# Part of the last pass's first step moved into the pass before it, with its weights converted in DRAM

**Profiler page.** One profiled execution on the slowest core, in us unless ns is written; L12 is line 12 of the kernel. 1 busy time (PEld: TensorE's weight loads), 2 busy tenths in 40 slices (PEclk: granted clock), 3 DMA queues, 4 the chain that ended last, 5 costly groups with the idle time before them and its releaser, 6 DMA issues.

```text
span 2758.7 us, 47829 instructions; the slowest of 8 cores (2719.6 to 2758.7 us)
## 1 busy us (share of the span) xinstructions
PE 2592.7 (94%) x16352; PEld 1282.2 (46%) x16352; DVE 1300.2 (47%) x2229; ACT 1143.6 (41%) x1859; POOL 604.7 (22%) x1003
## 2 busy tenths in 40 slices
PE   6999999977999998999999996799999999999998
PEld 3445555533444443555555553344444444444443
DVE  1445555556666634677777764223223232323222
ACT  4334454434554634777777773112121212112110
POOL 2122222212555541122222222200001010100000
PEclk8889999988999999999999997899999999999999
DMA  9323343323554535234333427861101010111101
GB/s 190 96 85 102 110 112 108 109 85 107 146 169 145 157 112 123 85 108 123 105 98 106 123 78 137 173 137 42 62 31 62 31 69 28 70 41 69 39 24 46
DMA packets 97594, 264.92 MB, mean 96 GB/s; under 512 B 9680, under 2 KB 40528, under 8 KB 97360
## 3 DMA queue, kind: packets, MB, share of 16 engines
q1 hardware_dynamic: 44016, 151.23, 17.7%
q0 software_dynamic: 53344, 110.64, 16.6%
HBM read 220.41 MB, written 67.11 MB: 104 GB/s over the span
## 4 chain that ended last, share of the span: by engine, by line
PE 81%; POOL 5%; issue 3%; ACT 3%; DMA 3%; DVE 2%; DVEq 2%; POOLq 1%; SPq 0%; ACTq 0%
PE p_pg L1930 24%; PE p_pd L1946 12%; PE p_pj L480 9%; PE p_pj L1424 6%; PE p_pj L501 4%; PE p_pj L582 4%; PE p_pj L1435 4%; PE p_pj L1448 3%; PE p_pj L223 2%; PE p_pj L930 2%; POOL c_xt L318 2%; PE p_pj L957 2%; PE p_ppt L1487 1%; PE p_psc L1477 1%; DMA xmid<-c_xt 1%
## 5 line engine op out<-in xcount | busy, mean ns | idle before, releaser
L1930 PE MATMUL p_pg<-p_xnT,p_wg 128*128 128x512 bf16 x1536 | 364.5, 380 | 24.3 <-ACT p_sl L1878 22.8
L1930 PE MATMUL p_pg<-p_xnT,p_wu 128*128 128x512 bf16 x1536 | 363.4, 379 | 0.0
L1878 ACT ACTIVATE p_sl<-p_pg 128x512 f32<-128x512 f32 x192 | 114.5, 597 | 533.7 <-PE p_pg L1930 533.7
L1895 DVE TENSOR_TENSOR p_hrest<-p_pg,p_sl 128x512 bf16<-128x512 f32 x160 | 110.6, 691 | 400.6 <-PE p_pg L1930 400.6
L186 POOL TENSOR_SCALAR c_ve<-c_mvo 128x1 f32<-128x1 f32 x128 | 54.2, 424 | 1101.6 <-DVE c_mvo L261 1100.9
L1946 PE MATMUL p_pd<-p_wd,p_hrest 128*128 128x512 bf16 x1280 | 286.7, 379 | 0.0
L175 DVE BATCH_NORM_STATS2 c_sti<-c_xl 128x6 f32<-128x512 f32 x252 | 161.0, 681 | 199.6 <-DMA c_xl<-x_in 118.0
L1424 PE MATMUL p_pj<-p_xnT,p_wqkv 128*128 128x512 bf16 x1024 | 240.7, 390 | 14.3 <-ACT p_raw L1585 9.6
L1930 PEld LDWEIGHTS p_pg<-p_xnT,p_wg 128*128 128x128 bf16 x1536 | 150.4, 98 | 207.0 <-issue 26.9
L1930 PEld LDWEIGHTS p_pg<-p_xnT,p_wu 128*128 128x128 bf16 x1536 | 150.5, 98 | 181.9 <-issue 1.3
L186 POOL TENSOR_SCALAR c_ve<-c_mvi 128x1 f32<-128x1 f32 x128 | 51.4, 402 | 779.7 <-DVE c_mvi L180 768.3
(11 more groups left out here) (120 smaller groups left out, 4176.5 us busy)
## 6 DMA issues: line engine op xcount, KB each, us to landing
xmid<-c_xt POOLq DMA_DIRECT2D x96, 512.0 KB, 3.3
c_xl<-xmid SPq DMA_DIRECT2D x96, 512.0 KB, 4.2
c_xt<-xmid SPq DMA_DIRECT2D x96, 512.0 KB, 3.7
c_xt<-x_in SPq DMA_DIRECT2D x34, 512.0 KB, 4.4
p_swp<-p_raw SPq DMA_DIRECT2D x128, 128.0 KB, 3.0
y<-c_xt POOLq DMA_DIRECT2D x32, 512.0 KB, 3.0
c_xl<-x_in SPq DMA_DIRECT2D x30, 512.0 KB, 6.1
p_wqkv<-l1a_wqkvT POOLq DMA_DIRECT2D x6, 1024.0 KB, 12.3
```

The costliest lines, as they stand in the source:

```text
L1878: e.activation(self.silu[hc % 2], self.pg[(2 * hc) % 4], AF.Silu, scale=1.0 / 127.0).then_inc(self.s_sil, 1)
L1895: e.tensor_tensor(self.hact[hc], self.pg[(2 * hc + 1) % 4], self.silu[hc % 2], ALU.mult).then_inc(self.s_ha, 1)
L1930: ins = e.matmul(bank, w[hc // 6][:, o:o + 128], self.xnT[:, c * 512:(c + 1) * 512], start=(c == 0), stop=(c == NCH - 1))
```

**Starting point.**

- median of 3 runs: 2893.86 us (2736.08 to 3116.71)
- the profiled execution: 2760.25 us
- its span on the slowest core (core 7): 2758.7 us
- spans of the 8 cores: 2719.6 to 2758.7 us
- mean granted TensorE clock of the 8 cores: 0.959 to 0.976
- TensorE (PE) busy: 2592.7 us, 94% of the span
- VectorE (DVE), ScalarE (ACT), GpSimd (POOL) busy: 47%, 41%, 22%
- share of the chain that ended last: PE: 81%

**Reference program.**

```python
x = x + _layernorm(_L0_attn_ref(_layernorm(x), ...))
x = x + _layernorm(_L0_ffn_ref(_layernorm(x), ...))
# pass 3: rotary, causal softmax attention in blocks of 256, 16 heads of 64
x = x + _layernorm(_L1_attn_ref(_layernorm(x), L1_attn_Wqkv, L1_attn_Wout))
# pass 4: gated FFN, hidden width 3072, int32 weights times 1/127
x = x + _layernorm(_L1_ffn_ref(_layernorm(x), w_gate, w_up, w_down))

def _L1_ffn_ref(x, w_gate, w_up, w_down):
    wg, wu, wd = (w.astype(x.dtype) / 127.0 for w in (w_gate, w_up, w_down))
    gate = jnp.einsum('bsd,hd->bsh', x, wg)
    up = jnp.einsum('bsd,hd->bsh', x, wu)
    h = jax.nn.silu(gate) * up
    return jnp.einsum('bsh,dh->bsd', h, wd)
```

**Modification.**

- The 12 transfers that turn pass 4's int32 weights into bf16 go from DRAM to DRAM, two in each of the first six stripes of pass 3, into `wg16`, `wu16`, `wd16`. All loads to SBUF then read bf16.
- Chunks 0 to 11 of pass 4's first stripe are computed in pass 3's last stripe: nine in slots that held no dense matmul (3, 6 to 11, 14, 15), three in the tail between the last values, transposes and output projections. They use pass 3's ring of four PSUM banks.
- There silu is made from tanh: `(tanh(g/2) + 1) * g` on VectorE, then times `up/2` (with the factor 1/127).
- Gate and up of chunks 0 to 11 are loaded at the start of pass 3's last stripe, in pieces of 3, 3 and 6 chunks; gate of 12 to 17 right after, up of 12 to 17 after the last scores; 18 to 23 and all down weights after every engine has left pass 3. ScalarE and VectorE no longer wait for that.
- SBUF is laid out anew (`wout`, rotated q and k, `hact`), and the input statistics of the next stripe stand at other chunks of pass 4's first stripe.

```diff
 # L1Attn (pass 3)
+    def slot_fill(s, j):
+        if s + 1 < NSTRIPE or j not in (3, 6, 7, 8, 9, 10, 11, 14, 15):
+            return []
+        return [(3, 6, 7, 8, 9, 10, 11, 14, 15).index(j)]
 # pool
         for s in range(NSTRIPE):
+            if s == NSTRIPE - 1:
+                e.wait_ge(self.s_cv, 16 * 12)
+                e.wait_ge(self.s_mm, self.g_v(s, 3, 1) + 1)
+                e.wait_ge(self.s_rot, 4 * NSTRIPE)
+                for i in range(3):
+                    self.next.pool_w_in(e, i)
+                self.next.pool_w_gate(e, 3)
...
-            if s == NSTRIPE - 1:
-                e.wait_ge(self.s_mm, self.g_v(s, 3, 1) + 1)
-                e.wait_ge(self.s_rot, 4 * NSTRIPE)
-                for b in range(2):
-                    self.next.pool_w_in(e, b)
+            if s < 6:
+                for i in (2 * s, 2 * s + 1):
+                    self.next.pool_convert(e, i, self.s_cv)
             self.pool_params_out(e, 4 * s)
             self.pool_out(e, 4 * s)
+        e.wait_ge(self.s_smm, 16 * NSTRIPE)
+        self.next.pool_w_up(e, 3)
 # pe, and in the same places act and dve
+    def pe_fill(self, e, hc):
+        nx = self.next
+        nx.pe_gate(e, 0, hc, self.ring.take(e, ("g", hc), nx.s_sil, hc + 1))
+        nx.pe_up(e, 0, hc, self.ring.take(e, ("u", hc), nx.s_ha, hc + 1))
...
+                for hc in self.slot_fill(s, j):
+                    self.pe_fill(e, hc)
         n = 16 * NSTRIPE
         self.pe_values(e, n - 2)
         self.pe_probT(e, n - 1)
+        self.pe_fill(e, 9)
         self.pe_values(e, n - 1)
+        self.pe_fill(e, 10)
         for t in (2, 3):
             self.pe_o(e, NSTRIPE - 1, t)
+        self.pe_fill(e, 11)
         for t in (2, 3):
             for eh in range(2):
                 self.pe_w(e, NSTRIPE - 1, t, eh)
+    def act_fill(self, e, hc):
+        nx = self.next
+        e.wait_ge(nx.s_gmm, hc + 1)
+        if hc >= 2:
+            e.wait_ge(nx.s_ha, hc - 1)
+        e.activation(nx.silu[hc % 2], self.ring.bank(("g", hc)), AF.Tanh,
+                     scale=0.5 / 127.0).then_inc(self.s_th, 1)
+    def dve_fill(self, e, hc):
+        nx = self.next
+        sl = nx.silu[hc % 2]
+        e.wait_ge(self.s_th, hc + 1)
+        e.scalar_tensor_tensor(sl, sl, 1.0, self.ring.bank(("g", hc)),
+                               ALU.add, ALU.mult).then_inc(nx.s_sil, 1)
+        e.wait_ge(nx.s_sil, hc + 1)
+        e.wait_ge(nx.s_umm, hc + 1)
+        e.scalar_tensor_tensor(nx.hact[hc], sl, 0.5 / 127.0,
+                               self.ring.bank(("u", hc)),
+                               ALU.mult, ALU.mult).then_inc(nx.s_ha, 1)
 # L1Ffn (pass 4)
+    PIECES = ((0, 384), (384, 768), (768, 1536), (1536, 2304), (2304, 3072))
+    FIRST = 12
+    def pool_convert(self, e, i, sem):
+        w, b = i // 4, i % 4
+        q = ((slice(None), slice(b * 768, b * 768 + 768)) if w < 2 else
+             (slice(b * 768, b * 768 + 768), slice(None)))
+        src = self.cd[("l1f_wgT", "l1f_wuT", "l1f_wdT")[w]]
+        dst = self.cd[("wg16", "wu16", "wd16")[w]]
+        e.dma_start(dst[q], src[q]).then_inc(sem, 16)
...
     def pool(self, e):
         self.st.wait_ended(e, "pool", self.k)
-        for b in range(2, 4):
-            self.pool_w_in(e, b)
+        self.pool_w_in(e, 4)
         for b in range(4):
             self.pool_w_out(e, b)
...
     def act(self, e):
-        self.st.wait_ended(e, "act", self.k)
         for s in range(NSTRIPE):
-            for hc in range(self.NHC):
+            for hc in range(0 if s else self.FIRST, self.NHC):
...
     def dve(self, e):
-        self.st.wait_ended(e, "dve", self.k)
         for s in range(NSTRIPE):
-            for hc in range(self.NHC):
+            for hc in range(0 if s else self.FIRST, self.NHC):
```

More of the change, by code:

```diff
@@ L1182, in __init__ @@
         self.wqkv = sb(P + "_wqkv", [128, NCH * self.W3], BF16)
-        self.wout = sb(P + "_wout", [128, NCH * D], BF16)
         self.cosT = sb(P + "_cos", [128, SEQLEN], BF16)
@@ L1190, in __init__ @@
         self.swp = [sb(P + f"_swp{i}", [128, 2048], BF16) for i in range(2)]
-        self.qrot = [sb(P + f"_qrot{i}", [128, NCH * 512], BF16) for i in range(2)]
-        self.krot = [sb(P + f"_krot{i}", [128, NCH * 512], BF16) for i in range(2)]
+        self.qrot, self.krot = [], []
+        for i in range(2):
+            self.qrot.append(sb(P + f"_qrot{i}", [128, NCH * 512], BF16))
+            self.krot.append(sb(P + f"_krot{i}", [128, NCH * 512], BF16))
+        self.wout = sb(P + "_wout", [128, NCH * D], BF16)
         self.v1 = [sb(P + f"_v{i}", [128, TPS * H * 65], BF16) for i in range(2)]
@@ L1215, in __init__ @@
         self.s_nrm = n("out_normed")
+        self.s_th, self.s_cv = n("tanh"), n("weights_converted")
         self.s_otp, self.s_ofm = n("o_transposed"), n("ofm")
@@ L1264, in order @@
                 yield from (("d", g) for g in self.slot_dense(s, j))
+                for hc in self.slot_fill(s, j):
+                    yield from (("g", hc), ("u", hc))
+        yield from (("g", 9), ("u", 9), ("g", 10), ("u", 10))
         for t in (2, 3):
             yield "o", NSTRIPE - 1, t
+        yield from (("g", 11), ("u", 11))
         for t in (2, 3):
@@ L1280, in slot_tr @@
         return []
+    @staticmethod
+    def slot_fill(s, j):
+        if s + 1 < NSTRIPE or j not in (3, 6, 7, 8, 9, 10, 11, 14, 15):
+            return []
+        return [(3, 6, 7, 8, 9, 10, 11, 14, 15).index(j)]
     def slot_dense(self, s, j):
@@ L1514, in pe_values @@
         ins.then_inc(self.s_omm, 1)
+    def pe_fill(self, e, hc):
+        nx = self.next
+        nx.pe_gate(e, 0, hc, self.ring.take(e, ("g", hc), nx.s_sil, hc + 1))
+        nx.pe_up(e, 0, hc, self.ring.take(e, ("u", hc), nx.s_ha, hc + 1))
     def pe_psum_read(self, e):
+        e.wait_ge(self.next.s_ha, 12)
         e.wait_ge(self.s_ev, self.g_w(NSTRIPE - 1, 3, 1) + 1)
@@ L1669, in act @@
                         self.act_v(e, s + 1, j - 12, eh)
+                for hc in self.slot_fill(s, j):
+                    self.act_fill(e, hc)
         self.act_probT(e, 16 * NSTRIPE - 1)
+        for hc in range(9, 12):
+            self.act_fill(e, hc)
         for t in (2, 3):
@@ L1771, in dve @@
                         self.dve_ofm(e, key[1], key[2])
+                for hc in self.slot_fill(s, j - 1):
+                    self.dve_fill(e, hc)
                 if j in (0, 7, 8) and prv:
@@ L1789, in dve @@
                     self.dve_norm_out(e, 4 * s)
+        self.dve_fill(e, 8)
         self.dve_norm(e, 16 * NSTRIPE - 2)
+        self.dve_stats(e, 4 * NSTRIPE - 3)
+        self.dve_fill(e, 9)
         self.dve_norm(e, 16 * NSTRIPE - 1)
+        self.dve_norm_out(e, 4 * NSTRIPE - 3)
+        self.dve_fill(e, 10)
         for t in (2, 3):
             self.dve_ofm(e, NSTRIPE - 1, t)
-        for n in range(4 * NSTRIPE - 3, 4 * NSTRIPE):
+        self.dve_fill(e, 11)
+        for n in range(4 * NSTRIPE - 2, 4 * NSTRIPE):
             self.dve_stats(e, n)
@@ L1803, in __init__ @@
         self.NHC = HID // 128
-        self.wg = [sb(P + f"_wg{i}", [128, NCH * 768], BF16) for i in range(4)]
-        self.wu = [sb(P + f"_wu{i}", [128, NCH * 768], BF16) for i in range(4)]
+        self.wg, self.wu = [], []
+        for i in range(4):
+            self.wg.append(sb(P + f"_wg{i}", [128, NCH * 768], BF16))
+            self.wu.append(sb(P + f"_wu{i}", [128, NCH * 768], BF16))
         self.wd = [sb(P + f"_wd{i}", [128, 6 * D], BF16) for i in range(4)]
@@ L1809, in __init__ @@
         self.xnT = sb(P + "_xnT", [128, NCH * 512], BF16)
[L1810 to L1813, removed]
+        hact = sb(P + "_hact", [128, self.NHC * 512], BF16)
+        self.hact = [hact[:, c * 512:(c + 1) * 512] for c in range(self.NHC)]
         self.silu = [sb(P + f"_sl{i}", [128, 512], F32) for i in range(2)]
@@ L1820, in __init__ @@
         self.s_sil, self.s_ha = n("silu"), n("hact")
-        self.s_wg = [n(f"wg{i}") for i in range(4)]
-        self.s_wu = [n(f"wu{i}") for i in range(4)]
+        self.s_wg = [n(f"wg{i}") for i in range(5)]
+        self.s_wu = [n(f"wu{i}") for i in range(5)]
         self.s_wd = [n(f"wd{i}") for i in range(4)]
@@ L1839, in sp, with pool_w_piece, pool_w_gate, pool_w_up @@
                 self.sp_x_again(e, 4 * s + t)
[L1841 to L1846, removed]
+    PIECES = ((0, 384), (384, 768), (768, 1536), (1536, 2304), (2304, 3072))
[7 more added lines that the diff above has]
+        e.dma_start(dst[q], src[q]).then_inc(sem, 16)
+    def pool_w_piece(self, e, i, ws, dram, sems):
+        c0, c1 = self.PIECES[i]
+        b = c0 // 768
+        self.pool_load(e, ws[b].rearrange("p (c h) -> p c h", c=NCH)[
+            :, :, c0 - b * 768:c1 - b * 768], self.cd[dram], slice(c0, c1), sems[i])
+    def pool_w_gate(self, e, i):
+        self.pool_w_piece(e, i, self.wg, "wg16", self.s_wg)
+    def pool_w_up(self, e, i):
+        self.pool_w_piece(e, i, self.wu, "wu16", self.s_wu)
+    def pool_w_in(self, e, i):
```

(47 more changed lines are left out.)

**Effect.** Change in run time: -0.58%.

The changed kernel took 2726.34 us (median of 7 runs, lowest 2718.06), the kernel before 2740.8 us in the same comparison (lowest 2736.08). The ratio is 0.9942, with a 95% interval of 0.9924 to 0.9961: faster by 0.6%, some 16 us. In both kernels some executions were disturbed by a lower clock on one die; the ratio leaves them out.

The account below looks back on a forecast made before the run. TensorE was taken to bound the kernel nearly everywhere. The down phase 37 us sooner, less 3 us for late swaps and stores, gave 34 us: from 2745 to 2711 us, 8 times in 10 between 2680 and 2750.

Parts of the forecast that it names:

- the passes' meeting: From pass 3's last stripe into pass 4: moving 12 chunks starts the down phase near 1785 us, 37 us sooner.
- the price of the conversions: In six stripes of pass 3: added DMA work, at a DMA share of 0.30, charged 3 us.
- 3.45 us for each moved chunk: Pass 4's up phase: two products back to back cost about 3.45 us; 12 moved chunks remove 41 us.
- nine fuller slots: Pass 3's last stripe: slots with dense work last 5.3 us against 3.5 to 4.1, adding about 11 us.
- a wait of about 8 us for weights: Pass 4, chunk 18: waits about 8 us for weights issued after GpSimd has left pass 3, near 1746 us.
- The clock: Pass 3's last stripe: mean clock 0.69 before, should now stay full.
- The last down weights: After pass 3: transfers estimated at 6 to 7 us each, the last down quarter landing near 1786 us.
- strongest way to a loss: Six stripes: conversions hold back stores and SyncE's swaps, TensorE stalls some 12 us each, kernel near 2780 us; over 2% slower: 0.07.

**Why the size was off though the direction was right.**

- **What was forecast.** The forecast was a gain of 34 us, 2711 us; measured were 16 us by the ratio, 2726.34 us, inside the stated range of 2680 to 2750. The kernel got faster, as forecast, and the mechanism at the passes' meeting was right; the price of the conversions was not.
- **The meeting of the passes: right.** The forecast moved pass 4's first down phase 37 us forward by counting 3.45 us for each moved chunk, 11 us for nine fuller slots, and a wait of about 8 us for weights that are issued only after GpSimd has left pass 3. Measured from the start of pass 3's last stripe, the down phase came 41.2 us sooner (192.0 to 150.8 us). The clock helped, though it did not stay full as forecast: its mean in the last stripe rose from 0.69 to 0.93. The weight wait was 9.43 us. That the down phase was forecast near 1785 us and found at 1785.48, and the load behind the wait at 1746 and at 1746.17, is luck: the forecast counted from a core that began pass 3's stripes at 1087.8 us, the measured core began at 1057.6 and lost its lead of 30 us in the stripes that the conversions slowed. The 11 us for nine slots were the low end of their own rows (5.3 less 4.1 to 3.5 us, nine times, is 11 to 16), which did no harm to the sum. The last down weights, forecast near 1786 us, landed at 1784.6 on core 0 and held nothing up, as the matmuls of the down phase ran without a gap.
- **The conversions: the step that failed.** They were charged 3 us "for late swaps and stores". They cost 23.5 us: the seven stripes before the last took 562.8 us instead of 539.3. With the conversions alone added to the kernel before, these stripes took 564.4 us and the kernel was slower, ratio 1.0157 (1.0061 to 1.0253). With the conversions left out of the change they took 541.6 us. This is the main cause of the small gain: 41 us won, 23 us given back.
- **Why 3 us looked enough.** The price came from a mean DMA share of 0.30 in a full stripe. A mean doesn't tell what one late transfer does. Behind a pair of conversions of down weights (the last two of the six pairs) an x tile of 512 KB took 31.4 to 32.7 us to land instead of 4.2 to 5.0 (core 0), though it was on another queue: the conversions' packets of 33 KB held an engine for some 4.7 us each, and the x tile's 4 KB packets went one for one between them. The statistics of that tile stand ahead of a store in GpSimd's program, that store was issued 22.2 us into the stripe instead of 13.7, and SyncE, which works in order, waited for it before it issued the rope swaps (the copies that exchange blocks of partitions for the rotary embedding). These had no slack even before: VectorE already waited 12.0 us in pass 3 for them (core 0), and 31.0 us after the change. PE then waited 23.7 us for VectorE instead of 9.0, and part of what it did next ran at half clock: in the seven stripes 23.9 us stood at the clock of 0.50 where 6.8 did before (medians over the cores), which is, as an estimate, worth up to half of the added 17.1 us, 8 or 9 of the 23.5.
- **The proof of the last part of that path.** SyncE issues two residual loads, which wait for stores, ahead of the swaps. With the first two groups of swaps and one x load moved ahead of them, and nothing else, the seven stripes took 540.5 us and the kernel's ratio was 0.9879 (0.9832 to 0.9927). The conversions remained; only what stood between a late store and a swap had gone. That is 22.3 of the 23.5 us.
- **The loss that was named.** The forecast's strongest way to a loss was that conversions hold back the stores queued behind them, and with these SyncE's swaps, at 12 us for each of six stripes. Its end came true, at 1.5 to 8.2 us in each of the five stripes 2 to 6, and not at all in stripes 0 and 1. Its start did so only in part. In stripes 2 to 4 the store that SyncE waits for last landed 0.6 to 2.1 us later than before. In stripes 5 and 6, which lost most, it was issued 6.1 and 4.0 us late and landed in 3.0 us, as before: what was held back was an x tile on the other queue. The forecast had no term for that.
- **A second cost, which the change happens to miss.** With each pair moved behind an earlier store, the swaps themselves ran beside conversions, landed in 22.6 to 23.6 us, and the stripes took 613.5 us, ratio 1.0140 (1.0095 to 1.0185). So with the same bytes the conversions' place in the stripe decided between 562.8 and 613.5 us.
- **What the conversions buy.** With every load reading int32 as before, the rest of the change reached 0.9943 (0.9921 to 0.9966), the same as with them. They shorten the loads after pass 3 (29.4 us saved up to the second down phase) and cost 21.2 us in pass 3. The gain of the change as a whole is the moved chunks'.
- **What stays open.** That the size of the packets makes the down conversions the worse ones is read from the traces (33 KB against 1.5 KB at equal bytes); no run changed it alone. Stripe 0 loses nothing because the first pair is issued 53 us into it (core 0); why stripe 1 loses nothing wasn't tried, but only one x tile is issued behind that pair, and the store that SyncE waits for landed 16.9 us into the stripe, 16.7 before. How much of the gain of the swaps' new order the kernel before would also have isn't measured; its seven stripes, at 539.3 us, leave at most 3.6 us over one of 75.5 and six of 76.7.

The Trainium skill, in DMA: Bandwidth & Descriptors, section SWDGE vs HWDGE vs iDMA, has a transfer that changes the type issued by GpSimd alone. The traces agree as far as they go: all converting transfers here are GpSimd's, the queue that also carries the stores.

**What to carry to other kernels.**

Background transfers are not free because the mean DMA share is low: before adding some, look at the waits of each in-order queue for a short transfer with no slack, and at what stands ahead of it. An issuing engine that must wait for a store should issue first whatever doesn't depend on it; that one move was worth 22 us of the seven stripes here, and took the ratio from 0.9942 to 0.9879, about as much again as the whole change. And a large transfer is best priced by the slowest landing of the small ones beside it, not by its bytes: look at the size and time of its packets, and at which small transfer has to take turns with them.

**What the runs showed of the hardware.**

- DRAM-to-DRAM conversions from int32 to bf16 (1.5 MB written each, issued in pairs) landed 15.7 to 38.6 us after issue (core 0, all twelve).
- Those of the down weights, which are whole rows, moved in packets of 33 KB that held a DMA engine for some 4.7 us each; those of gate and up, which are slices of rows, in packets of 1.5 KB. Beside the first, SyncE's queue moved 81 packets of 4 KB while GpSimd's moved 80 (25 us, core 0). Two 512 KB loads issued 6 and 8 us behind such a pair landed after 31.4 to 32.7 us, and rope swaps of 128 KB issued 6 to 12 us behind one after 22.6 to 23.6 us. Behind pairs of gate or up conversions 512 KB loads landed after 9.1 to 16.5 us.
- The four down loads of 1.5 MB, at the end of the queue of weights after pass 3, took a median of 29.4 us to land when they read bf16 (the change) and 51.0 us when they read int32 (the change without the conversions).
- PE idle for 9.43 us came back at the half clock (granted clock 0.50 from 1754 to 1758 us): eight matmuls took 3.57 us instead of 1.89.
